# An FSMN and ternary layer: W1's low part on GpSimd, first products regrouped, loads and transposes reordered

## What was changed

GpSimd makes W1l, after VectorE's last normalised tiles of chunk 0 and W1h, ahead of its later clearing of T; VectorE no longer does. Chunk 0's W1h products of both output halves come first for each half d of the channels, and then the two W1l products. The ternary transposes come ahead of all four tiles of chunk 1. The identity and the first half of chunk 1 are loaded ahead of W1. ScalarE takes chunk 1's square root ahead of the ternary weights' magnitudes.

```diff
@@ sync: loads
+            sp.dma_start(ident[:, :], ident_in).then_inc(ident_loaded, 16)
+            sp.dma_start(x[:, CH:CH + 2, :], x_dram[:, CH:CH + 2, :]).then_inc(x1_loaded[0], 16)
             sp.dma_start(W1[:, :, :], W1_in.rearrange("(h p) c -> p h c", p=P)).then_inc(W1_loaded, 16)
-            sp.dma_start(ident[:, :], ident_in).then_inc(ident_loaded, 16)
-            for u in range(2):
-                sp.dma_start(x[:, CH + 2 * u:CH + 2 * u + 2, :], x_dram[:, CH + 2 * u:CH + 2 * u + 2, :]).then_inc(x1_loaded[u], 16)
+            sp.dma_start(x[:, CH + 2:2 * CH, :], x_dram[:, CH + 2:2 * CH, :]).then_inc(x1_loaded[1], 16)
@@ gpsimd
             clear_T(range(0, 7))
             pool.wait_ge(xn_first[1], 2)
+            pool.wait_ge(W1h_done, 1)
+            nc.gpsimd.tensor_tensor(W1l[:, :, :], W1[:, :, :], W1h[:, :, :].bitcast(f32), ALU.subtract).then_inc(W1l_done, 1)
             clear_T(range(7, 13))
@@ scalar
             x_high(0)
+            root(turn(1), 1)
             act.wait_ge(w_loaded, 16)
             nc.scalar.activation(wmag, w, ACT.Abs, accum_out=wabs[:, 0:1]).then_inc(wabs_done, 1)
-            root(turn(1), 1)
             nc.scalar.activation(wsign, w, ACT.Sign).then_inc(wsign_done, 1)
@@ vector
             normalise_rest()
-            dve.wait_ge(W1h_done, 1)
-            V.tensor_tensor(W1l[:, :, :], W1[:, :, :], W1h[:, :, :].bitcast(f32), ALU.subtract).then_inc(W1l_done, 1)
@@ tensor
+            def first_high():
+
+                for d in range(KH):
+                    pe.wait_ge(hi_done[d], 1)
+                    for h in range(KH):
+                        mm(pT_ps[h][:, :], W1h[:, d, h * P:(h + 1) * P], hi[0][d][:, :], start=(d == 0), stop=False)
+                    pe.wait_ge(W1l_done, 1)
+                    for h in range(KH):
+                        mm(pT_ps[h][:, :], W1l[:, d, h * P:(h + 1) * P], hi[0][d][:, :], start=False, stop=False)
...
             transposes(0, 0)
             pe.wait_ge(W1h_done, 1)
-            pe.wait_ge(W1l_done, 1)
-            project_high(0)
+            first_high()
             pe.wait_ge(wabs_done, 1)
...
             project_low(0)
-            transposes(1, 1, range(0, 2))
             pe.wait_ge(tern_done, 1)
             for d in range(KH):
                 for o in range(KH):
                     last = nc.tensor.transpose(y_ps[1][:, d * D + o * P:d * D + (o + 1) * P], tern[:, o, d * P:(d + 1) * P], ident[:, :])
             last.then_inc(wT_mm, 1)
-            transposes(1, 1, range(2, CH))
+            transposes(1, 1)
             pe.wait_ge(wT_done, 1)
             feed_forward(0)
```

More of the change, by code:

```diff
@@ L681, in project_high @@
                     for c in halves:
-                        h, d = (a, c) if k else (c, a)
+                        h, d = (a, c)
                         if h == halves[0]:
```

## The computation

```python
x  = input                                  # (2, 2048, 256), float32
xn = layernorm(x)                           # over the last axis, no affine part
p  = xn @ W1 + bias1                        # 256 -> 256
p  = fsmn_memory(p, memory_weights)         # a causal filter of 40 taps per channel along the
                                            # sequence, plus memory_weights[0] * (total - band sum)
attn = p @ W2 + bias2
delta = 0.7 * mean(abs(weight))
tern  = where(weight > delta, 1, where(weight < -delta, -1, 0))
ffn = xn @ (tern * alpha).T + bias
out = x + attn + ffn
```

## Where the time went without the edit

| | before |
|---|---|
| median of 3 runs (lowest to highest), us | 105.31 (105.16 to 105.54) |
| the profiled execution's own time, us | 105.12 |
| its span, us | 103.0 |
| TensorE (PE) busy, us | 98.0 |
| VectorE (DVE) busy, us | 86.2 |
| ScalarE (ACT) busy, us | 69.4 |
| GpSimd (POOL) busy, us | 59.6 |

### One profiled run, no edit

How to read it: one execution, slowest core, us unless ns; L and a number is a source line. 1 busy time by engine, 2 the same in 40 slices (tenths; PEclk the granted TensorE clock), 3 DMA queues, 4 the chain that set the end, 5 groups by cost and what they waited for, 6 DMA issues and landing times.

```text
span 103.0 us, 3250 instructions
## 1 busy us (share of the span) xinstructions
PE 98.0 (95%) x1296; PEld 91.9 (89%) x1296; DVE 86.2 (84%) x180; ACT 69.4 (67%) x144; POOL 59.6 (58%) x97
## 2 busy tenths in 40 slices
PE   6996999999999999999999999999999999999990
PEld 6974879898989898898989999999999999999980
DVE  0589999997979889755955999999968999997961
ACT  5167778989696979696935044449988899995000
POOL 7939615866596969498674400000556399999100
PEclk9999999999999999999999999999999999999998
DMA  2998792299995039990000000000000006476896
GB/s 44 306 321 236 259 363 83 51 305 291 147 132 89 3 61 169 155 164 11 0 0 6 0 6 6 0 6 6 6 0 6 0 0 204 144 252 214 266 341 218
DMA packets 29310, 12.55 MB, mean 122 GB/s; under 512 B 19398, under 2 KB 29254, under 8 KB 29296
## 3 DMA queue, kind: packets, MB, share of 16 engines
q1 hardware_dynamic: 29296, 12.35, 45.9%
HBM read 8.02 MB, written 4.33 MB: 120 GB/s over the span
## 4 chain that ended last, share of the span: by engine, by line
PE 89%; DVE 3%; DMA 3%; ACT 2%; issue 1%
PE xT_ps L770 10%; PE y_ps L770 10%; PE o_ps L712 8%; PE pT_ps L687 8%; PE pT_ps L695 7%; PE o_ps L713 7%; PE pT_ps L688 7%; PE xT_ps L674 7%; DMA x<-n_L_attn_input_data_dram 3%; PE pT_ps L783 2%; PE pT_ps L791 2%; PE pT_ps L785 2%; PE o_ps L791 2%; PE xT_ps L791 2%; PE xT_ps L785 2%; PE o_ps L785 2%
## 5 line engine op out<-in xcount | busy, mean ns | idle before, releaser
L297 POOL TENSOR_TENSOR lo<-p,hi 128x512 fp32r<-128x512 f32 x14 | 18.3, 1336 | 19.5 <-ACT hi L437 19.4
L291 POOL TENSOR_TENSOR x<-x,ffn 128x512 f32<-128x512 f32 x16 | 20.4, 1295 | 3.2 <-ACT ffn L359 3.2
L514 DVE STREAM_TRANSPOSE p<-pT_ps 128x512 f32<-128x512 f32 x16 | 16.8, 1107 | 5.7 <-PE pT_ps L695 5.7
L602 DVE STREAM_TRANSPOSE p<-T 128x512 f32<-128x512 f32 x16 | 16.9, 1091 | 0.0
L329 ACT ACTIVATE xn<-x,shift,rstd 128x256 f32<-128x256 f32 x30 | 15.7, 592 | 1.4 <-POOL shift L281 0.5
L712 PE MATMUL o_ps<-wT,hi 128*128 128x256 f32 x64 | 16.3, 290 | 0.3 <-ACT wT L378 0.3
L713 PE MATMUL o_ps<-wT,lo 128*128 128x256 f32 x64 | 15.7, 282 | 0.0
L466 DVE BATCH_NORM_STATS2 stats<-x 128x6 f32<-128x256 f32 x32 | 11.2, 412 | 3.6 <-DMA x<-n_L_attn_input_data_dram 3.6
L687 PE MATMUL pT_ps<-hi,W1h 128*128 128x512 f32 x32 | 12.7, 398 | 0.9 <-ACT hi L352 0.9
L352 ACT ACTIVATE hi<-xT_ps 128x512 fp32r<-128x512 f32 x16 | 9.4, 595 | 5.2 <-PE xT_ps L674 5.2
L688 PE MATMUL pT_ps<-hi,W1l 128*128 128x512 f32 x32 | 12.6, 395 | 0.0
(11 more groups left out here) (98 smaller groups left out, 207.4 us busy)
## 6 DMA issues: line engine op xcount, KB each, us to landing
out_dram<-x SPq DMA_DIRECT2D x15, 256.0 KB, 2.4
x<-n_L_attn_input_data_dram SPq DMA_DIRECT2D x6, 512.0 KB, 6.4
T<-padded_taps SPq DMA_DIRECT2D x16, 128.0 KB
x<-n_L_attn_input_data_dram SPq DMA_DIRECT2D x4, 256.0 KB, 3.6
W<-in_L_attn_W_dram SPq DMA_DIRECT2D x2, 256.0 KB, 4.1
ffn<-in_L_ffn_weight_dram SPq DMA_DIRECT2D x1, 256.0 KB, 4.9
W1out<-in_W1out_dram SPq DMA_DIRECT2D x1, 256.0 KB, 5.2
out_dram<-x SPq DMA_DIRECT2D x2, 128.0 KB, 2.0
```

Of the source, the lines that this page charges most:

```text
L291: nc.gpsimd.tensor_tensor(at, at, ffn[u][:, :].rearrange("p (t c) -> p t c", t=2), ALU.add).then_inc(ffn_added[u], 1)
L297: nc.gpsimd.tensor_tensor(ylo[h][k % PAIRS][:, :], yT[h][:, k * N:(k + 1) * N], yhi[h][k % PAIRS][:, :].bitcast(f32), ALU.subtract).then_i ...
L514: V.transpose(dst.rearrange("p r b n -> p (b n) r"), pT_ps[h][:, :].rearrange("p (n i) -> p n i", i=L)[:, :, ::-1]).then_inc(p_done[h], 1)
L602: V.transpose(yT[h][:, k * N:(k + 1) * N].rearrange("p (n i) -> p n i", i=L), src).then_inc(turned[h], 1)
```

## On the chip

New time over old: 0.996, so close to no change.

| | before | changed |
|---|---|---|
| median, us (19 runs each) | 105.31 | 104.85 |
| lowest to highest, us | 105.11 to 105.81 | 104.57 to 105.47 |
| the profiled execution's own time, us | 105.12 | 104.57 |
| its span, us | 103.0 | 102.4 |
| PE / DVE / ACT / POOL busy, us | 98.0 / 86.2 / 69.4 / 59.6 | 97.5 / 85.6 / 69.4 / 60.7 |

The ratio is 0.996, with a 95% interval of 0.9943 to 0.9976: 0.2 to 0.6% faster, and 0.42 us by the ratio.

The account below looks back on a forecast made before the run. The prediction took TensorE to bound the kernel, busy 98.0 of 103.0 us. Idle 0.25 us, 0.11 us of low products and an estimated 0.1 us more sum to about 0.46 us saved: 104.85 us, range 104.5 to 105.3.

Parts of the forecast that it names:

- TensorE sets the end: Whole kernel: TensorE busy 98.0 of 103.0 us, no wait showing from the first feed-forward products on, so early savings reach the end whole.
- The gap before the feed-forward products: TensorE before the first feed-forward product: idle 0.25 us for ScalarE's ternary copy would go, plus an estimated 0.1 us for overlapping matmuls.
- The low products' 0.11 us: Chunk 0's four low products span 1.21 us against chunk 1's 1.10, held by VectorE's second low part; 0.11 us would go.
- VectorE's relief: VectorE loses W1's subtraction, 0.69 us at 7.9; chunk 1's statistics, second low part and ternary weights come up to that much earlier.
- The costs hide: GpSimd's 1.34 us subtraction ends near 9.3 behind two W1h products, some 0.47 us; W1 lands about 6.5 to 7.0, before 7.3.
- the route to slower that the prediction named: W1 queues behind x's rows until about 8.6, high parts slip, about 0.9 us lost, giving 105.75 us; slower 0.11.

## Looking back

### Why the prediction was right, and where its steps were off

**The main cause.** The kernel became 0.4% faster (105.31 to 104.85 us; ratio 0.996, interval 0.9943 to 0.9976) because the ternary weights' transposes moved ahead of all four tiles of chunk 1. The way from the first of these transposes over ScalarE's copy to the first feed-forward product takes 1.28 to 1.29 us in all eight traces of this case, with either order, and the copy ends 0.05 us before the product in each. The new order starts that way 0.43 us earlier, by putting four of TensorE's other transposes behind it instead of ahead, so that the copy runs beneath eight transposes and not four. With that order alone put into the kernel before, the time was 104.71 us against 105.17 (ratio 0.995); with all of the change but that order it was 105.24 against 105.17 (ratio 1.0018, no gain). Between the low products and the first feed-forward product lie 2.76 us in every trace without the order and 2.32 to 2.33 in every trace with it.

**TensorE sets the end, so an early gain arrives whole: right.** The first feed-forward product came 0.65 us earlier in the trace, and the span ended 0.6 us earlier (103.0 to 102.4). TensorE shows no wait behind it in either trace. Its last product started at 99.97 us before and at 99.34 after, 84.87 and 84.89 us behind the first feed-forward product. Before:

```profile
99.97 0.28 PE L791 MATMUL pT_ps<-W2h,lo 128*128 128x256 f32 x1
```

and after:

```profile
99.34 0.28 PE L799 MATMUL pT_ps<-W2h,lo 128*128 128x256 f32 x1
```

**The gap before the feed-forward products, forecast at 0.25 us of idle and 0.1 more: right in mechanism, too small.** The gain there measured 0.43 us. The idle time in front of an instruction runs from the modelled end of the matmul before it, and matmuls overlap: the four transposes ahead of the gap start 0.11 us apart but are recorded as 0.27 us each, so the gap hides part of its own length. Starts tell it: from the low products to the first feed-forward product 2.76 us before, less 2.33 after. The Trainium skill says of that end, in Perfetto Trace Analysis, Tensor Engine Instruction, that the profile estimates it from the instruction's size and does not observe it. The trace agrees in so far as the transposes' recorded end, 14.64 us in the changed kernel, lies behind the start of the product after them, 14.45. With the new order the wait left the profile's list without being quite gone: from the start of eight transposes to the feed-forward product behind them it is 0.85 us, against 0.79 in a later chunk of the kernel before, an estimated 0.06 us.

**The low products' 0.11 us, held by VectorE's second low part: wrong.** They took 1.21 us before and 1.20 after, although that low part was done 0.86 us earlier. Before, it was ready at 12.37 us, ahead of 12.91, when the first product that needs it started. The longer time sits in the first of the four, at 502 ns against 395 to 398, in both kernels; it stands behind the short matmuls of the tap sums. The prediction compared chunk 0 with chunk 1 and took the difference for a wait, though no wait was listed there. The instructions on the projection's banks, first 16 us, show it before:

```profile
L695 PE MATMUL pT_ps<-lo,W1h x4: 395/398/502, 12.3 to 13.1; 128*128 128x512 f32 x4
```

and after:

```profile
L705 PE MATMUL pT_ps<-lo,W1h x4: 394/396/502, 12.1 to 12.9; 128*128 128x512 f32 x4
```

**VectorE's relief: it did come, but was not what paid.** The ternary weights started 0.83 us earlier (12.29 to 11.46), and TensorE had no use for it: before, they were ready at 13.03, ahead of 13.38, when TensorE was through with the low products. The relief only widens a margin. With the order alone ScalarE was through with normalising chunk 1 0.12 us before the transposes let its copy start, and with the two always-true waits (told next) left out as well only 0.01 us before; in the changed kernel it idled 0.41 us there.

**A term that the prediction lacked: 0.11 us at the first product.** From ScalarE's high part to the first product the chain showed 0.25 us of issue before and 0.14 after. Leaving out two always-true waits of chunk 0, with nothing else changed, gave 0.14 as well: TensorE's queue then has one semaphore instruction ahead of the first product instead of two. The regrouped loop has no such waits, and that, not the order of its products, saved the 0.11 us in the trace; in the time it is not resolved (105.07 against 105.17 us, ratio 0.9989, interval 0.9977 to 1.0002). So the predicted 0.46 us was met with terms that offset one another: 0.08 too little at the gap, 0.11 too much at the low products, 0.11 missing at the first product. These terms make 0.54 us in the traces, and the median moved by 0.46, within an interval of 0.25 to 0.60. That it came out at just the predicted 104.85 us is luck in part.

**The costs hide: right for the median, with less room than the forecast gave.** GpSimd's subtraction took 1.27 us (1.34 forecast) and ended at 9.17, ahead of its use at 9.54. W1 landed at 6.8, within the forecast 6.5 to 7.0. But with the same order of loads it landed at 7.4 and 7.5 in two other kernels' traces, later than ScalarE comes to it. With all of the change but the transposes' order, the W1l products then started only at 9.62, right behind GpSimd's 9.57, and this stretch of TensorE took 0.21 us longer than in the changed kernel's trace. This begins as the route to slower that the prediction named, with a late W1, but it reached TensorE over W1's low part. The high part, which the prediction feared for, did not slip (8.13 us against 8.16 in the changed kernel). And it cost a fraction of the forecast, which was a landing at 8.6 and 105.75 us.

**Open.** What the loads' order costs on average was not settled: alone it gave 105.30 against 105.14 us (ratio 1.0013, interval 0.9996 to 1.0031), and the changed kernel with the old order of loads gave 0.9956 against 0.996. The kernel before with only the transposes' order changed and the two waits left out (104.68 against 105.17 us, ratio 0.9944) is at least as fast as the full change within these intervals, so no run shows a gain from the moved loads or from GpSimd's making W1's low part. The moved square root and the regrouped products were not tried alone.

### What to carry to other kernels

Where the bounding engine waits for another engine's copy of its own earlier result, look first for independent work of that engine that stands ahead of the result and can stand between it and its use: the order alone gave the 0.43 us here, and easing a third engine without it gave nothing. Size such a gap from start to start against the same stretch without the wait, not by the idle time in front of the waiting matmul. That a wait has left the list does not show that it is gone: set the user's start against the producer's end, which here were 0.05 us apart with the wait listed and without. Before a relief is counted, compare when the eased result was ready with when it was taken: one that was already early gains nothing by being earlier.

### What was unexpected of the hardware

A semaphore wait that is always true, put between the wait that really blocks and the matmul, took 0.11 us of TensorE's path: 0.25 us with it and 0.14 without it in the chain of waits. TensorE's queue had two semaphore instructions ahead of that matmul with it, and one without it. The landing of one 256 KB load, issued at the same 2.7 us with the same loads ahead of it, lay between 6.8 and 7.5 us in three traces.
